# A graph-network kernel: who normalises the gathered edge rows, and how the edge indices reach the core

### What is the reference?

```python
h = maximum(layernorm(x), 0)
for l in range(2):                       # layers one and two
    s = sum(K[src] * Q[dst] * E) / sqrt(DH); score = exp(clip(s, -5, 5))
    wV, Z = segment_sum(V[src] * score, dst), segment_sum(score, dst)
    h1 = layer_norm(h + (wV / (Z + 1e-6)) @ wo + bo)
    h  = layer_norm(h1 + relu(h1 @ w1 + b1) @ w2 + b2)
x = x + h
h = maximum(layernorm(x), 0)             # layer three: qk[dst] * qk[src], softmax over each segment
x = x + layernorm(segment_sum(attn * v[src], dst) @ o_w + o_b + h)
```

### What does the change do?

VectorE multiplies the rows of all 25 units in the edge phases of layers one and three, at the end of its body of a unit; GpSimd keeps only the scatter there. The edge indices come as 25 rows of 1000 with one neighbour on either side, by two long and two short transfers on SyncE's queue; ScalarE's queue loads none. VectorE converts these rows to float, TensorE turns them by 18 small transposes into one PSUM bank, and VectorE copies them out into the tables that were loaded directly before. The clearing of `carryT` moves from GpSimd to VectorE, and the indices for the gather are finished ahead of the flags for the segments.

```diff
-        src_i = sb("src_i", [128, ET], i32)
-        dst_i = sb("dst_i", [128, ET], i32)
-        prev_i = sb("prev_i", [128, EUNITS], i32)
-        next_i = sb("next_i", [128, EUNITS], i32)
+        edges_i = sb("edges_i", [64, EP * GP + 2], i32)
+        dst_i, src_i = edges_i[0:EUNITS, :], edges_i[32:32 + EUNITS, 0:EP * GP]
         dst_f = sb("dst_f", [128, ET])
         shift_f = sb("shift_f", [128, ET])
         far_f = sb("far_f", [128, ET])
...
+        dst_w, src_w = (OUT[0:EUNITS, h, :, :].rearrange("p g d -> p (g d)") for h in range(2))
...
-            sp.dma_start(columns(dst_i[0:EP, :]), by_unit(dst)).then_inc(e_loaded, 16)
-            sp.dma_start(columns(src_i[0:EP, :]), by_unit(src)).then_inc(e_loaded, 16)
+            grid = dst.rearrange("(u e) -> u e", e=EP * GP)
+            sp.dma_start(dst_i[:, 1:EP * GP + 1], grid).then_inc(e_loaded, 16)
+            sp.dma_start(src_i[:, :], src.rearrange("(u e) -> u e", e=EP * GP)).then_inc(e_loaded, 16)
+            sp.dma_start(dst_i[1:EUNITS, 0:1], grid[0:EUNITS - 1, EP * GP - 1:EP * GP]).then_inc(e_loaded, 16)
+            sp.dma_start(dst_i[0:EUNITS - 1, EP * GP + 1:EP * GP + 2], grid[1:EUNITS, 0:1]).then_inc(e_loaded, 16)
             sp.wait_ge(ones_set, 2)
...
-                        if nxt in RAW and i + 2 < FIRST + 2:
+                        if nxt in RAW and i < 3:
                             load_x(nxt, Unit(i + 2))
...
-            pool.memset(carryT[:, :], 0.0)
             pool.wait_ge(idx_ready, 1)
             pool.drain().then_inc(prep, 1)
-
-            def hold(sem_, value):
-
-                pool.wait_ge(sem_, value)
-                pool.sem_inc(passed, 1)
...
-            def norm_x(ph, u):
-                g, h = 2 * GP, u.slot
-                hold(*x_rstd_ready.done(ph, u))
-
-                hold(*ends_in_psum.before(ph, u))
-                pool.tensor_tensor(out=N0[:, h, :, :], in0=XM[:, h, :, :],
-                                   in1=st0[:, h, 3, :].unsqueeze(2).to_broadcast([128, g, D]), op=ALU.mult
-                                   ).then_inc(x_normed.sem, 1)
-
             def edges(ph):
                 def body(at):
-                    if ph in RAW:
-                        for u in at(2):
-                            if u.n >= FIRST:
-                                norm_x(ph, u)
                     for u in at(-3):
                         scatter(ph, u)
                 return body
...
-            grid = dst.rearrange("(u p g) -> p u g", p=EP, g=GP)
-            act.wait_ge(ones_set, 1)
-            act.dma_start(prev_i[1:EP, :], grid[0:EP - 1, :, GP - 1]).then_inc(e_loaded, 16)
-            act.dma_start(next_i[0:EP - 1, :], grid[1:EP, :, 0]).then_inc(e_loaded, 16)
-            act.dma_start(prev_i[0:1, 1:EUNITS], grid[EP - 1:EP, 0:EUNITS - 1, GP - 1]).then_inc(e_loaded, 16)
-            act.dma_start(next_i[EP - 1:EP, 0:EUNITS - 1], grid[0:1, 1:EUNITS, 0]).then_inc(e_loaded, 16)
             act.wait_ge(ones_set, 2)
...
-            for t in (dst_i, src_i):
-                dve.memset(t[:, :], FAR if t is dst_i else 0)
-            dve.memset(prev_i[:, :], -1)
-            dve.memset(next_i[:, :], -1)
+            for k in (0, EP * GP + 1):
+                dve.memset(dst_i[:, k:k + 1], -1)
             chain(dve.drain())
...
-            dve.wait_ge(e_loaded, 96)
-            chain(dve.tensor_copy(dst_f[:, :], dst_i[:, :]))
-            dve.tensor_copy(shift_f[:, 1:ET], dst_f[:, 0:ET - 1])
+            def by_column(t):
+                return t[0:EP, :].rearrange("p (u g) -> p g u", g=GP)
+
+            def turned(k, n=GP):
+                return banks[0:EP, 7, EUNITS * k:EUNITS * (k + n)].rearrange("p (g u) -> p g u", u=EUNITS)
+
+            dve.memset(dst_f[:, :], float(FAR))
+            for t in (shift_f, far_f, carryT):
+                dve.memset(t[:, :], 0.0)
+            dve.memset(gidx[:, :, :], 0)
+            dve.wait_ge(e_loaded, 64)
+            dve.tensor_copy(dst_w[:, 0:EP * GP + 2], dst_i)
+            dve.tensor_copy(src_w[:, 0:EP * GP], src_i)
+            dve.drain().then_inc(idx_float, 1)
+            dve.wait_ge(idx_turned, 1)
+            dve.tensor_copy(by_column(dst_f), turned(1))
+            dve.tensor_copy(by_column(shift_f), turned(0))
+            dve.tensor_copy(by_column(far_f), turned(2))
+            for s in range(2):
+                dve.tensor_copy(gidx[0:EP, :, s:GP:2].rearrange("p u j -> p j u"), turned(10)[:, 1 - s:GP:2, :])
             chain(dve.drain())
-            dve.tensor_copy(by_unit(shift_f)[:, :, 0], prev_i[:, :])
-            chain(dve.drain())
+            chain(dve.tensor_scalar(out=head[:, :], in0=dst_f[:, :], scalar1=float(N - 1), scalar2=None, op0=ALU.min))
+            dve.tensor_copy(gidx[:, :, GP:2 * GP], by_unit(head))
+            dve.drain().then_inc(idx_ready, 1)
+            dve.wait_ge(idx_ready, 1)
             chain(dve.tensor_tensor(out=cont[:, :], in0=dst_f[:, :], in1=shift_f[:, :], op=ALU.is_equal))
+            chain(dve.tensor_tensor(out=shift_f[:, :], in0=dst_f[:, :], in1=far_f[:, :], op=ALU.is_equal))
             dve.tensor_copy(by_unit(first)[:, :, 0], by_unit(cont)[:, :, 0])
             dve.tensor_copy(inner[:, :], cont[:, :])
             chain(dve.drain())
             dve.memset(by_unit(inner)[:, :, 0:1], 0.0)
-            dve.tensor_copy(shift_f[:, 0:ET - 1], dst_f[:, 1:ET])
+            chain(dve.scalar_tensor_tensor(out=far_f[:, :], in0=shift_f[:, :], scalar=float(FAR), in1=dst_f[:, :],
+                                           op0=ALU.mult, op1=ALU.add))
+            dve.tensor_copy(sidx[:, :], far_f[:, :])
             chain(dve.drain())
-            dve.tensor_copy(by_unit(shift_f)[:, :, GP - 1], next_i[:, :])
             chain(dve.tensor_tensor_scan(out=head[:, :], data0=inner[:, :], data1=first[:, :], initial=0.0,
                                          op0=ALU.mult, op1=ALU.add))
             dve.tensor_copy(through[:, :], by_unit(head)[:, :, GP - 1])
...
-            chain(dve.tensor_tensor(out=far_f[:, :], in0=dst_f[:, :], in1=shift_f[:, :], op=ALU.is_equal))
-            chain(dve.scalar_tensor_tensor(out=far_f[:, :], in0=far_f[:, :], scalar=float(FAR), in1=dst_f[:, :],
-                                           op0=ALU.mult, op1=ALU.add))
-            dve.tensor_copy(sidx[:, :], far_f[:, :])
-            for s in range(2):
-                dve.tensor_copy(gidx[:, :, s:GP:2], by_unit(src_i)[:, :, 1 - s:GP:2])
-            chain(dve.tensor_scalar(out=dst_f[:, :], in0=dst_f[:, :], scalar1=float(N - 1), scalar2=None, op0=ALU.min))
-            dve.tensor_copy(gidx[:, :, GP:2 * GP], dst_f[:, :].rearrange("p (u g) -> p u g", g=GP))
-            dve.drain().then_inc(idx_ready, 1)
+            chain(dve.drain())
 
             dve.wait_ge(w_loaded, 16 * N_W)
...
@@ -1309,8 +1291,7 @@
                         whole_sums(ph, u)
                     if ph in RAW:
                         for u in at(2):
-                            if u.n < FIRST:
-                                norm_x(ph, u)
+                            norm_x(ph, u)
                 return body
...
+            pe.wait_ge(pool_set, 2)
+            pe.wait_ge(idx_float, 1)
+            for k in range(GP + 2):
+                pe.transpose(banks[0:EP, 7, EUNITS * k:EUNITS * (k + 1)], dst_w[:, k:k + GP * (EP - 1) + 1:GP],
+                             ident[0:EUNITS, 0:EUNITS])
+            for g in range(GP):
+                k = GP + 2 + g
+                ins = pe.transpose(banks[0:EP, 7, EUNITS * k:EUNITS * (k + 1)], src_w[:, g:g + GP * (EP - 1) + 1:GP],
+                                   ident[0:EUNITS, 0:EUNITS])
+            ins.then_inc(idx_turned, 1)
             pe.wait_ge(w_loaded, 16 * N_W)
             pe.wait_ge(m_loaded, 16 * N_M)
-            pe.wait_ge(pool_set, 2)
             pe.wait_ge(idx_ready, 1)
```

More of the change, by code:

```diff
@@ L35 @@
 EPS, ZEPS = 1e-5, 1e-6
-FIRST = 3
 LN_EXP_SET = 6
@@ L322, in build @@
         w_loaded, m_loaded, ones_set, prep = sem("w_loaded"), sem("m_loaded"), sem("ones_set"), sem("prep")
-        pool_set, passed = sem("pool_set"), sem("passed")
+        pool_set = sem("pool_set")
         w_turned, w_taken = sem("w_turned"), sem("w_taken")
         e_loaded, idx_ready = sem("e_loaded"), sem("idx_ready")
+        idx_float, idx_turned = sem("idx_float"), sem("idx_turned")
         runs_ready, runs_stored, runs_loaded = sem("runs_ready"), sem("runs_stored"), sem("runs_loaded")
@@ L408, in _ @@
         def _(sp):
[L410 to L414, removed]
             for k in range(2):
```

### Where does the old version spend its time?

The page is one execution under the profiler, slowest core; times in us unless marked ns, Lnnn a source line. Parts: engine busy times, 40 slices in busy tenths (PEclk is TensorE's granted clock), DMA queues, the critical chain, the costliest instruction groups (busy, mean ns, idle before and its releaser), DMA issues.

```text
span 2899.3 us, 33802 instructions
## 1 busy us (share of the span) xinstructions
PE 2320.3 (80%) x10305; PEld 1044.2 (36%) x10305; DVE 2309.2 (80%) x3282; ACT 1972.3 (68%) x3798; POOL 1953.5 (67%) x1864
## 2 busy tenths in 40 slices
PE   1999999957888849999999698885677777367763
PEld 1333333324444413333333344442233333234441
DVE  4887888848999718888888478884899999588983
ACT  1998999955666628888888366663688888345552
POOL 5777777703777767777776046566777777768886
PEclk9999999988999969999999799997899999688776
DMA  5444444421222015556565232230677777322210
GB/s 62 129 145 145 147 142 148 133 96 60 69 70 67 28 62 174 188 193 197 188 199 187 93 98 90 89 93 29 184 233 233 231 236 228 109 92 72 72 61 30
DMA packets 190189, 369.76 MB, mean 128 GB/s; under 512 B 60334, under 2 KB 66742, under 8 KB 189942
## 3 DMA queue, kind: packets, MB, share of 16 engines
q1 hardware_dynamic: 123714, 310.65, 31.8%
q0 software_dynamic: 58016, 56.92, 9.2%
q10 hardware_dynamic: 8280, 0.03, 0.2%
HBM read 234.34 MB, written 135.80 MB: 128 GB/s over the span
## 4 chain that ended last, share of the span: by engine, by line
PE 49%; POOL 18%; DVE 14%; issue 11%; ACT 3%; DMA 3%; ACTq 1%; POOLq 1%; DVEq 0%; SPq 0%
POOL GB L661 13%; PE banks L1424 9%; PE banks L1416 8%; PE banks L1435 7%; PE banks L1431 6%; POOL out_dram L670 4%; PE banks L1443 4%; PE banks L1388 3%; PE banks L1378 3%; DVE S L1266 3%; PE banks L1405 2%; DVE NT L1098 2%; PE banks L1407 2%; PE banks L1356 1%; PE banks L1547 1%
## 5 line engine op out<-in xcount | busy, mean ns | idle before, releaser
L661 POOL DMA_INDIRECT GB<-in_x_dram,gidx x400 | 424.3, 1061 | 139.1 <-issue 139.1
L661 POOL DMA_INDIRECT GB<-normed,gidx x400 | 394.7, 987 | 130.9 <-issue 121.7
L661 POOL DMA_INDIRECT GB<-x,gidx x400 | 383.3, 958 | 130.8 <-issue 121.3
L1416 PE MATMUL banks<-SQ,mean 128*128 128x512 f32 x738 | 430.9, 667 | 5.0 <-ACT SQ L748 3.3
L753 ACT ACTIVATE LG<-banks,vec 128x512 f32<-128x512 f32 x369 | 251.9, 683 | 175.2 <-PE banks L1416 169.5
L670 POOL DMA_INDIRECT x<-OUT,sidx x200 | 208.6, 1043 | 234.5 <-DVE OUT L1141 168.8
L760 ACT ACTIVATE HID<-banks,vec 128x512 f32<-128x512 f32 x492 | 309.6, 681 | 52.6 <-PE banks L1424 45.8
L1098 DVE SCALAR_TENSOR_TENSOR NT<-banks,vec,R 128x512 f32<-128x512 f32 x369 | 274.5, 744 | 70.0 <-ACT R L755 69.8
L1424 PE MATMUL banks<-NT,w 64*128 64x512 f32 x984 | 282.3, 649 | 45.2 <-DVE N L1124 38.5
L748 ACT ACTIVATE SQ<-banks,vec 128x512 f32<-128x512 f32 x369 | 241.1, 685 | 72.3 <-PE banks L1407 39.6
L1443 PE MATMUL banks<-ident,ZT 128*128 128x128 f32 x1476 | 249.5, 294 | 42.6 <-ACT ZT L775 37.4
(11 more groups left out here) (150 smaller groups left out, 4704.1 us busy)
## 6 DMA issues: line engine op xcount, KB each, us to landing
X<-x SPq DMA_DIRECT2D x194, 256.0 KB
X<-in_x_dram SPq DMA_DIRECT2D x96, 512.0 KB
ends<-GB SPq DMA_DIRECT2D x75, 512.0 KB, 4.6
X<-ends SPq DMA_DIRECT2D x50, 512.0 KB
out_dram<-OUT SPq DMA_DIRECT2D x97, 256.0 KB
normed<-N SPq DMA_DIRECT2D x48, 512.0 KB
N<-normed SPq DMA_DIRECT2D x48, 512.0 KB
x<-OUT SPq DMA_DIRECT2D x48, 512.0 KB
```

What stands on the lines that cost most here:

```text
L661: pool.indirect_dma_start(out=GB[:, slot, g, :], out_offset=None, in_=table[l][:, :], in_offset=bass.IndirectOffsetOnAxis(ap=gidx[:, u, g: ...
L1416: pe.matmul(in_variance(ph, u), mean[:, :], SQ1[:, u.slot, :], start=True, stop=True).then_inc(variance_ready.sem, 1)
```

### What were the times without the change?

| | |
|---|---|
| time, median of 3 runs (lowest to highest) | 2896.74 us (2891.95 to 2897.27) |
| profiled execution: time, span | 2901.14 us, 2899.3 us |
| mean granted TensorE clock | 0.93 |
| busy: PE / VectorE / ScalarE / GpSimd | 2320.3 / 2309.2 / 1972.3 / 1953.5 us |

### Did it help?

Run time stayed within half a per cent, up by 0.46%.

| | before | after |
|---|---|---|
| median | 2898.0 us (6 runs) | 2911.04 us (6 runs, 2909.43 to 2913.38) |
| ratio, 95% interval | | 1.0046 [1.0033, 1.0059] |
| span of the profiled execution | 2899.3 us | 2911.5 us |

A forecast was written before the change was run, and what follows sets the result against it. It took small loads to hold up the start and VectorE to bound the edge phases of layers one and three. 16.5 (start) + 2 (both phases) + 2 (GpSimd), about 20 us off, gave 2876 us, range 2866 to 2887.

The forecast's parts named there:

- 2 from GpSimd at the end: Layer three's edge phase: GpSimd, nearly full at 48.19 busy of 60 us, once relieved reaches the last scatters perhaps 2 us earlier.
- The start: Before the first dense phase: without index loads on ScalarE's queue, weights arrive by about 20 us; about 16.5 us off.
- The listed terms: VectorE's start: clearing done at 8.5 us, moved tables 4, converting 2, transposes 3.5, copies 2, flags and heads 5; near 26.
- The trade on VectorE: Edge phases of layers one and three: scan 1.28 us shorter, multiplication 1.22 added, 22 units; about 1 us gained per phase.
- The way to the other side: Edge phases: scan stays long for another reason, 44 multiplications add 53 us against 17 won; near 2933 us; slower 0.05.
- Layer three: Its edge phase: about 1 us gained from VectorE's trade, and relieved GpSimd at the last scatters perhaps 2 us earlier.

### Why was the prediction wrong?

It forecast 20 us off (16.5 from the start, about 1 from each of the two edge phases, 2 from GpSimd at the end) and the kernel became 13 us slower.

**The main cause.** Layer one's edge phase grew from 359.6 to 403.0 us by two things that the forecast left out, each shown by a kernel that took it away. First, a wait: VectorE's long scan had covered ScalarE's copies and square, which end 2.24 us after the scan begins; once the scan took 1.29 us, VectorE waited 0.97 us per unit for that square. With ScalarE's square moved ahead of its copies, and nothing else, the phase took 376.9 us. Second, TensorE's clock: VectorE's multiplication stands ahead of the attention rows, so TensorE waited 1.47 us for them in each unit instead of 0.34, and the granted clock in the phase's middle (700 to 940 us) fell from 1.00 to 0.92. With TensorE's value products made twice, the second time only to fill that wait, it was 0.59 us, the clock was 1.00 again and the phase took 378.8 us. With both edits it took 356.8 us and the kernel 2867.75 us, against 2899.52 of before. That the multiplication's place makes the attention rows late is read from the trace; no run moved it behind them.

**The start: right, with luck in the last microsecond.** 16.5 us were forecast; the first sum over rows began 16.7 us earlier (34.17 instead of 50.84). With the start changed alone the kernel took 2882.14 us, 17.4 less than before. VectorE was to reach the turned weights near 26 us and did at 25.78, since the estimate was added up from VectorE's own program: the last load of weights, issued at 15.96 us and 2.9 us on its way, was there by about 18.9. The listed terms (8.5 for the first clearing, then 4, 2, 3.5, 2 and 5) add to 25.0, not 26. Measured they were 8.1, then 4.3, 1.7, 4.4, 2.6 and 4.7, so the transposes and the copies behind them took the microsecond that no listed term held. And the forecast named the indices on ScalarE's queue alone. SyncE's queue was held too (7.76 us by the second load of indices, 8.17 by a bias load behind it), and its last load of weights was issued at 30.68 us. With that one 3.5 us on its way, freeing ScalarE's queue alone would have let TensorE begin near 34 us, an estimate from these rows, instead of at 21.12; the long rows of indices on SyncE's queue were needed as well.

**The trade on VectorE: right in its terms, wrong as a sum.** The step that failed reads "1.28 off, 1.22 on: about 1 us gained per phase". Both numbers were met (2576 to 1292 ns; 1219 ns). But an engine that is busy for 92% of a phase isn't the only thing on its loop: an instruction that gets shorter gains only until the next thing that runs beside it ends. The trace before showed how near that was: ScalarE's square ended at 777.12 us and the sum that needs it began at 777.39. The slack was 0.27 us and the saving counted on was 1.28, which leaves 1.0 of it as a wait. So a unit at full clock took 15.95 instead of 15.03 us, 0.92 more, some 20 us over 22 units; the rest is the clock.

**The clock: not in the sum at all.** The multiplication was counted for its length and not for what its place in VectorE's order makes TensorE wait for. At the lower level the four matmuls of the hidden layer took 2.08 us instead of 1.13 and the two behind them 1.80 instead of 1.13. They stand on the loop: that unit was longer by the same 1.62 us than the next, at full clock.

**The way to the other side: wrong mechanism, right side.** What the prediction named as the way to a slower kernel was that the scan stays long for another reason and 53 us are added. The scan did fall: beside GpSimd's multiplication it had waited for that to end. Before the change the multiplication ran from 774.42 to 776.32 us, and the scan that began at 774.88 ended at 777.46, 1.14 us after the other was done, near the 1.29 us that it takes alone. The page SBUF — State Buffer of the Trainium skill, section "SBUF: two separate sides", says that VectorE and GpSimd share a pair of ports that one instruction holds to its end. The trace agrees. In the 43 units of layers one and three in which the two met, the scan ended 1.09 to 1.15 us after the multiplication, also where that began 0.12 us ahead of it (a scan of 2.87 us) instead of the usual 0.4 to 0.5. In one unit of layer three the scan was the first to begin, by 0.68 us, and waited all the same (3.73 us).

**Layer three: right side, too small.** 1 us and 2 at the end were forecast; the phase gave 11.6 and the end nothing (48.8 us before, 48.9 after). GpSimd had gone from scatters to multiplication and back almost without a pause there, and now waits for VectorE. With the multiplications given back to GpSimd the phase took 344.2 us, so the gain does come from moving them. VectorE's busy time in it fell by 4 us (284.3 to 280.1), as its scans went from 2.57 to 1.24 us there; how the other 7 divide between GpSimd's pace and TensorE's clock (0.79 to 0.82) was not tried. The wait for ScalarE's square didn't arise there.

### What carries over to other kernels?

When a change shortens an instruction, look up what else runs beside it and when that ends: the gain stops there, and only the slack in the trace (here 0.27 us) tells how soon. When work moves onto an engine, look also at which engine waits longer for it, since a TensorE that pauses in each unit can pay with its clock, which no sum of durations shows. Two parts of a change that share nothing (here the start and the edge phases) are better measured apart: together they hid a gain of 17.4 us and a loss of 28.9 (2911.04 less 2882.14).

### What did the runs show of the hardware?

TensorE's clock fell in a phase in which the engine stayed about 80% busy and no single wait was longer than about 1.5 us. The granted clock was 0.54 just behind a wait of 1.47 us for the attention rows and one of 0.69 after 0.66 us of matmuls (the lower of the two levels, 1.2 GHz, nearly throughout), and 1.00 again 4 us on. The page TensorE: Matmul & The Clock Gate of the Trainium skill, section "What's actually happening", says that the clock is set by how busy the array has been of late, and the trace agrees: 0.9 us more of matmuls per unit whose results were already there brought it from 0.92 back to 1.00 and made the kernel 19 us faster (2911.04 to 2891.92).

The sum of the waits does not tell when it falls. Per unit they were 2.41 us before the change, with the clock at 1.00, and 2.53 with the value products made twice, also at 1.00; they were 3.41 after the change and 2.3 to 2.5 with ScalarE's square moved ahead, both at 0.92. The two kernels that lost the clock are those with a single wait of 1.5 to 1.6 us for the attention rows; in the other two the longest of a unit in the phase's middle was 1.09 and 1.25. After the change the same waits left the clock at 1.00 in some units and cost it in 14: what decides from unit to unit, no run shows.

Loads of single indices held the queue that issued them, though not each for its own size. Of the four on ScalarE's queue the first, of 3,100 indices, was issued in 0.56 us, the second, of the same shape, in 10.45, the third, of 24 indices, in 8.32, and the fourth, of 24, in 0.74. The bias loads behind them took 0.62 to 0.71 us each, as they did without any index loads on the queue (0.62 to 0.74), and the last was then issued 18.6 us earlier.
